# Values moved by DMA, layer 0 sums in PSUM, bias rows by GpSimd, keys of six tiles projected early, last finishes reordered

### What does this kernel compute?

```python
# x, ctx: (128, 64, 128).  H = 16 heads, dh = 8
# layer 0: queries from x, keys and values from ctx; masked *queries* get a constant score
q = relu(x @ Wq + bq); k = relu(ctx @ Wk + bk); v = relu(ctx @ Wv + bv)
a = softmax(where(m, q @ k.T / sqrt(dh), 1e-9))
x = layernorm(a @ v + x)                          # no output projection
# layer 1: self attention on x;  layer 2: queries from x, keys and values from ctx
x = layernorm(x + mha(x, x, sa_w...))             # with biases and an output projection
x = layernorm(x + mha(x, ctx, ca_w...))
x = layernorm(x + relu(x @ ff_w1 + ff_b1) @ ff_w2 + ff_b2)
```

### What does the change do?

- Values of tiles 3 to 23: ScalarE writes them with one instruction into Vn, and four DMAs per tile, issued by SyncE, move them into Vx. Vx has another order: pairs of heads are innermost. The later loads are issued between these DMAs.
- Layer 0's weighed values stay in PSUM (weighed_at) for the residual.
- The bias rows b_v are projected in rounds 2 and 3 into the projection bank, copied by ScalarE and added by GpSimd.
- Keys of tiles 18 to 23 (layer 2, whose keys come from ctx) are projected and copied in rounds 5 to 10.
- ScalarE scales rows for tiles 0 to 17 (before: 0 to 7 and the even ones of 8 to 15).
- The transposes back take 114 of 128 partitions.
- The first tile's keys are taken by VectorE; GpSimd spreads the second half of a tile's keys after the root and shift; the first loads are reordered, and there are four more warm-up matmuls.
- In the FFN the finishes of the last tiles come after the moments of later tiles.

```diff
+MOVED_FROM = 3
+AHEAD = {5: 18, 6: 19, 7: 20, 8: 21, 9: 22, 10: 23}
+NORMS_ON_ACT = G - 6
-B_V_AT = (2, 9)
-B_V_ADDED_AT = (4, 10)
+USED = (HP - 1) * 32 + 2 * VC
+B_V_AT = (2, 3)
+LATER = {3: "1", 4: "2", 6: "x", 8: "w_1", 10: "w_2"}
...
-        Vx = sb("Vx", [P, SLOTS, 2, PAIRS, 2, VC])
+        KT_ahead = sb("KT_ahead", [P, len(AHEAD), P])
+        Vx = sb("Vx", [P, SLOTS, 2, 2, VC, PAIRS])
+        Vn = sb("Vn", [P, 2, 2, VC, PAIRS])
...
+        def weighed_at(g):
+            at = Y_AT if g.layer or g.par == 0 else Y_AT + P
+            return tail_bank[:, at:at + P]
...
         def on_act(n):
-            return n < TILES or n < 2 * TILES and n % 2 == 0
+            return n < NORMS_ON_ACT
...
+            def move_values(g):
+                sp.wait_ge(v_ready, g.n)
+                if g.n >= SLOTS:
+                    sp.wait_ge(pv_done, g.n - SLOTS + 1)
+                for b in range(2):
+                    for e in range(2):
+                        sp.dma_start(Vx[e * S:(e + 1) * S, g.slot, b, e, :, :], Vn[b * S:(b + 1) * S, g.par, e, :, :])\
+                            .then_inc(v_moved[g.par], 16)
...
+            def project_ahead(g):
+                n = ahead_of(g)
+                if n == 0:
+                    pe.wait_ge(w_later_loaded[g.layer - 1], 16)
+                else:
+                    pe.wait_ge(ahead_copied, n)
+                pe.wait_ge(turned_loaded[LOAD_OF[g.tile]], 16)
+                nc.tensor.matmul(ot_bank[:, F_IN_AT:F_IN_AT + P], w_of(g, 0), kv_in(g), start=True, stop=True)\
+                    .then_inc(ahead_projected, 1)
...
             def weigh_values(g):
-                wait_values(pe, max(g.n, 1))
+                if g.n >= MOVED_FROM:
+                    pe.wait_ge(v_moved[g.par], moves(g.n))
+                else:
+                    wait_values(pe, max(g.n, 1))
...
-                                Vx[:, g.slot, b, h * HP + c, :, :], PT[:, g.par, h, c, b * S:(b + 1) * S],
+                                Vx[:, g.slot, b, :, :, h * HP + c], PT[:, g.par, h, c, b * S:(b + 1) * S],
...
-                    last = nc.tensor.transpose(tail_bank[:, h * P:(h + 1) * P], OT[:, g.par, h, :], ident[:, :])
+                    last = nc.tensor.transpose(tail_bank[:, h * P:h * P + USED], OT[0:USED, g.par, h, :],
+                                               ident[0:USED, 0:USED])
...
-                nc.tensor.matmul(score_banks[:, 0, (n + 2) * P:(n + 3) * P], b_v(n + 1).to_broadcast([P, P]),
+                nc.tensor.matmul(proj_bank[:, IN_AT:IN_AT + P], b_v(n + 1).to_broadcast([P, P]),
                                  w_o[:, n, :], start=True, stop=True).then_inc(b_v_projected, 1)
...
+            def take_values_to_move(g):
+                act.wait_ge(projected, g.n + 1)
+                if g.n >= MOVED_FROM + 2:
+                    act.wait_ge(v_moved[g.par], moves(g.n - 2))
+                else:
+                    act.wait_ge(v_ones, 3)
+                nc.scalar.activation(Vn[:, g.par, :, 0:DH, :],
+                                     v_at(g).rearrange("p (c e d) -> p e d c", e=2, d=DH),
+                                     ACT.Relu if g.layer == 0 else ACT.Copy).then_inc(v_ready, 1)
...
                 exponentials(Tile(i), 0)
-                take_values(Tile(i + 2), 0)
-                take_values(Tile(i + 2), 1)
+                take_values_to_move(Tile(i + 2))
                 copy_ot(Tile(i - 1))
+                if i in AHEAD:
+                    take_ahead(Tile(AHEAD[i]))
...
             def normalise(g):
-                nc.vector.tensor_tensor(attn[:, g.par, :, :].rearrange("p (c e) d -> p c e d", e=2),
+                if g.layer:
+                    to = attn[:, g.par, :, :].rearrange("p (c e) d -> p c e d", e=2)
+                else:
+                    to = weighed_at(g).rearrange("p (c e d) -> p c e d", e=2, d=DH)
+                nc.vector.tensor_tensor(to,
                                         outputs()[:, :, :, 0:DH], inv, ALU.mult).then_inc(attn_ready, 1)
...
-            for f in range(4, TILES):
-                f_residual(f)
-                moments(fn, f)
-                mean(fn, f)
-                f_finish(f - 1)
-                f_scale(f)
-            f_finish(LAST_F)
...
+            f_residual(7)
+            moments(fn, 7)
+            mean(fn, 7)
+            f_finish(5)
+            f_scale(6)
+            f_finish(6)
+            f_scale(7)
+            f_finish(7)
```

More of the change, by code:

```diff
@@ L103, in build @@
         tile_of = sb("tile_of", [P, TILES], BF16)
+        b_v_out = sb("b_v_out", [P, ATTN - 1, D])
         lay_bias = sb("lay_bias", [P, P])
@@ L174, in build @@
         b_v_projected = sem("b_v_projected")
+        b_v_copied = sem("b_v_copied")
         shifts_added = sem("shifts_added")
@@ L179, in build @@
         first_queries = sem("first_queries")
+        first_taken = sem("first_taken")
         first_spread = sem("first_spread")
@@ L188, in build @@
         v_by_dve = sem("v_by_dve")
+        v_moved = [sem("v_moved0"), sem("v_moved1")]
+        ahead_projected = sem("ahead_projected")
+        ahead_copied = sem("ahead_copied")
         k_spread = sem("k_spread")
@@ L262, in head_values, with is_ahead, ahead_of @@
         def head_values(g, b, e):
-            return Vx[e * S:(e + 1) * S, g.slot, b, :, e, 0:DH]
+            return Vx[e * S:(e + 1) * S, g.slot, b, e, 0:DH, :].rearrange("p d c -> p c d")
+        def is_ahead(g):
+            return g.n >= min(AHEAD.values())
+        def ahead_of(g):
+            return g.n - min(AHEAD.values())
         def b_k(layer):
@@ L298, in wait_normed, with wait_spread @@
             engine.wait_ge(normed_by_act if on_act(n) else normed_by_dve, count)
+        def wait_spread(engine, n):
+            if n == 0:
+                engine.wait_ge(first_spread, 1)
+            else:
+                engine.wait_ge(k_spread, n)
         def wait_values(engine, n):
@@ L305, in wait_values, with moves @@
                 engine.wait_ge(v_ready, n + 1 - (n > BY_DVE))
+        def moves(n):
+            return 64 * ((n - MOVED_FROM) // 2 + 1)
         def hid_at(f, c):
@@ L336, in load_x, with load_by @@
                     .then_inc(x_loaded[n], 16)
+            def load_by(name):
+                if name == "x":
+                    load_x(1)
+                elif name == "w_1":
+                    sp.dma_start(w_1[:, :], a["weights"][:, W_1:W_2]).then_inc(w_ff_loaded, 16)
+                elif name == "w_2":
+                    sp.dma_start(w_2[:, :, :].rearrange("p c d -> p (c d)"), a["weights"][:, W_2:W_2 + FF])\
+                        .then_inc(w_ff_loaded, 16)
+                else:
+                    load_later(int(name))
+            def move_values(g):
[6 more added lines that the diff above has]
+                            .then_inc(v_moved[g.par], 16)
+            sp.dma_start(first_q[:, :], a["first_q"]).then_inc(first_q_loaded, 16)
             sp.dma_start(mask_i[:, :], a["mask"].rearrange("(t q) -> t q", q=P)).then_inc(mask_loaded, 16)
-            sp.dma_start(first_q[:, :], a["first_q"]).then_inc(first_q_loaded, 16)
             load_turned(0)
@@ L346, in _ @@
                 .then_inc(rows_loaded, 16)
[L347 to L357, removed]
+            for n in range(MOVED_FROM, G):
+                if n in LATER:
+                    sp.wait_ge(scored, n)
+                    load_by(LATER[n])
+                move_values(Tile(n))
             for t in range(TILES):
@@ L386, in project_keys @@
                     wait_values(pe, g.n - 1 if g.n > 3 else 0)
+                if is_ahead(g):
+                    return
                 last = nc.tensor.matmul(k_at(g), w_of(g, 0), kv_in(g), start=True, stop=True)
@@ L420, in score @@
                 pe.wait_ge(q_ready, g.n + 1)
[L421 to L424, removed]
+                wait_spread(pe, g.n)
+                if g.n:
                     pe.wait_ge(shift_ready[0], g.n)
@@ L559, in _ @@
             pe.wait_ge(one_set, 1)
-            warm_up(24)
+            warm_up(28)
             project_keys(Tile(0))
@@ L582, in _ @@
                     turn_inputs(Tile(i + 3))
+                elif i in B_V_AT:
+                    project_b_v(B_V_AT.index(i))
                 project_keys(Tile(i + 2))
@@ L587, in _ @@
                     turn_back(Tile(i - 2))
+                if i in AHEAD:
+                    project_ahead(Tile(AHEAD[i]))
                 if exists(i - 3) and Tile(i - 3).layer:
@@ L653, in copy_inputs, with copy_b_v @@
                                      bias=norm_b(g.layer - 1), scale=norm_g(g.layer - 1)).then_inc(in_copied, 1)
+            def copy_b_v(n):
+                act.wait_ge(b_v_projected, n + 1)
+                nc.scalar.activation(b_v_out[:, n, :], proj_bank[:, IN_AT:IN_AT + P], ACT.Copy).then_inc(b_v_copied, 1)
             def take_keys(g):
-                if g.n == 0:
-                    act.wait_ge(first_keys, 1)
-                elif g.n < 3:
```

(97 more changed lines are left out.)

20 lines of the change are left out of this document (6 added, 14 removed).

### What did one profiled run look like?

One profiled execution on the slowest core, in us unless ns is written; L12 is line 12 of the kernel. 1 busy time (PEld: TensorE's weight loads), 2 busy tenths in 40 slices (PEclk: granted clock), 3 DMA queues, 4 the chain that ended last, 5 costly groups with the idle time before them and its releaser, 6 DMA issues.

```text
span 116.1 us, 4944 instructions; the slowest of 8 cores (113.8 to 116.1 us)
## 1 busy us (share of the span) xinstructions
PE 109.3 (94%) x1796; PEld 89.9 (77%) x1796; DVE 100.2 (86%) x257; ACT 93.0 (80%) x298; POOL 80.4 (69%) x186
## 2 busy tenths in 40 slices
PE   6999999999999999999999999999999999999920
PEld 6768877778766687678987779877788789999920
DVE  5244897999999999999999999999999974977991
ACT  2417788899999999999999999999988867687700
POOL 5206137568888988888789797897887425989661
PEclk9999999999999999999999999999999999999999
DMA  3899320302012030000000000000000000000111
GB/s 82 159 228 228 127 68 9 90 0 73 3 22 77 6 90 6 3 0 6 0 6 0 3 6 6 3 6 0 0 6 3 6 0 6 6 23 23 41 50 45
DMA packets 3977, 4.38 MB, mean 38 GB/s; under 512 B 361, under 2 KB 3314, under 8 KB 3954
## 3 DMA queue, kind: packets, MB, share of 16 engines
q1 hardware_dynamic: 3664, 3.87, 13.0%
q10 hardware_dynamic: 290, 0.21, 0.7%
HBM read 3.55 MB, written 0.52 MB: 35 GB/s over the span
## 4 chain that ended last, share of the span: by engine, by line
PE 59%; DVE 19%; issue 8%; POOL 7%; DMA 3%; POOLq 1%; SPq 0%; DVEq 0%
PE pt_bank L442 14%; PE score_banks L430 10%; PE ot_bank L458 8%; DVE row_max L816 6%; PE proj_bank L410 3%; PE ot_bank L482 3%; PE tail_bank L472 3%; DMA with_w_q<-first_q 3%; PE proj_bank L387 3%; DVE shifted L824 3%; PE tail_bank L491 3%; PE proj_bank L395 3%; DVE a_z L866 2%; POOL f_rstd L1018 2%; PE proj_bank L525 2%
## 5 line engine op out<-in xcount | busy, mean ns | idle before, releaser
L1009 POOL TENSOR_TENSOR Kx<-KT,own_head 128x256 f32<-128x256 f32 x47 | 28.5, 627 | 16.3 <-ACT KT L664 16.0
L816 DVE TENSOR_REDUCE row_max<-score_banks 128x16 f32<-128x1024 f32 x24 | 28.9, 1205 | 5.0 <-PE score_banks L430 4.9
L824 DVE TENSOR_TENSOR shifted<-score_banks,row_max 128x512 f32<-128x512 f32 x48 | 30.9, 686 | 0.8
L692 ACT ACTIVATE PT<-pt_bank 128x512 f32<-128x512 f32 x48 | 29.0, 604 | 1.6 <-PE pt_bank L442 1.2
L442 PE MATMUL pt_bank<-ident,shifted 128*128 128x128 f32 x192 | 29.8, 278 | 0.4
L442 PEld LDWEIGHTS pt_bank<-ident,shifted 128*128 128x128 f32 x192 | 21.6, 141 | 3.0 <-DVE shifted L824 1.8
L683 ACT ACTIVATE Vx<-proj_bank 64x64 f32<-64x64 f32 x88 | 19.6, 223 | 1.1 <-PE proj_bank L414 0.3
L458 PEld LDWEIGHTS ot_bank<-PT,Vx 128*18 128x18 f32 x768 | 11.2, 97 | 8.8 <-issue 8.6
L430 PE MATMUL score_banks<-Kx,QT 32*64 32x256 f32 x384 | 17.0, 409 | 0.2
L458 PE MATMUL ot_bank<-PT,Vx 128*18 128x64 f32 x768 | 15.4, 221 | 0.0
L1018 POOL TENSOR_TENSOR a_rstd<-a_var_eps,neg_half 128x1 f32<-128x1 f32 x24 | 13.6, 567 | 2.0
(11 more groups left out here) (123 smaller groups left out, 217.2 us busy)
## 6 DMA issues: line engine op xcount, KB each, us to landing
wide_rows<-wide SPq DMA_DIRECT2D x1, 704.0 KB, 9.6
xcT<-turned SPq DMA_DIRECT2D x1, 512.0 KB, 7.6
state<-x SPq DMA_DIRECT2D x2, 256.0 KB, 6.5
w<-weights SPq DMA_DIRECT2D x2, 256.0 KB, 2.8
out<-state SPq DMA_DIRECT2D x8, 64.0 KB, 1.6
w_kqv<-weights SPq DMA_DIRECT2D x2, 192.0 KB, 2.5
xcT<-turned SPq DMA_DIRECT2D x1, 256.0 KB, 5.8
with_w_k<-first_k ACTq DMA_DIRECT2D x1, 137.0 KB, 2.7
```

The source lines that it names most:

```text
L692: nc.scalar.activation(PT[:, g.par, h, :, :].rearrange("p c q -> p (c q)"), pt_bank[:, :], ACT.Exp, scale=SCALE).then_inc(pt_ready[h], 1)
L816: nc.vector.tensor_reduce(row_max[:, g.par, :, :].rearrange("p g (r h) -> p (g r) h", h=OWN), every, AX.X, ALU.max).then_inc(max_ready, 1)
L824: nc.vector.tensor_tensor(shifted[:, g.par, h, :, :].rearrange("p (r h) k -> p r h k", h=OWN), scores(h), top.to_broadcast([P, 2, OWN, S]) ...
L1009: last = nc.gpsimd.tensor_tensor(Kx[:, g.par, b, :, :], keys, own, ALU.mult)
```

### How fast was the old version?

| | |
|---|---|
| time, median of 2 runs | 118.64 us (117.3 and 119.99) |
| the profiled execution: its own time, span of its slowest core | 117.87 us, 116.1 us |
| spans of the 8 cores | 113.8 to 116.1 us |
| busy, share of the span: PE, PEld, DVE | 109.3 us 94%, 89.9 us 77%, 100.2 us 86% |
| busy, share of the span: ACT, POOL | 93.0 us 80%, 80.4 us 69% |
| chain that ended last, by engine | PE 59%, DVE 19%, issue 8%, POOL 7%, DMA 3% |
| granted TensorE clock of the cores | 0.987 to 1.0 |

### What was expected?

The prediction took VectorE's chain, with TensorE nearly full, to bound layer 0, and TensorE alone later. Gains of 1.4, 0.9, 0.5 and 0.4 us summed to 3.2 us off 118.64; it forecast 115.2 us, range 112.9 to 118.2.

### What happened to the run time?

Run time went down by 0.69%.

The changed kernel takes 115.65 us (median of 20 runs, 115.42 to 116.97), the kernel before 116.75 us (median of 19 runs, 116.31 to 119.99; the 118.64 us above came from two runs). The ratio is 0.9931, 95% interval 0.9901 to 0.9962: faster by 0.4 to 1.0%, about 0.8 us; the two medians lie 1.1 us apart. Medians here are over all runs, ratios leave out the few runs in which some cores were slow. The profiled execution took 115.4 us.

The account below looks back on a forecast made before the run.

Parts of the forecast that it names:

- The chances: Whole kernel: faster by over 2% 0.58, within 2% 0.30, slower by over 2% 0.12.
- VectorE's addition in layer 0: Layer 0's residual: operand from PSUM cuts 470 ns to about 245, 1.8 us on VectorE's path, counted as 1.4.
- since TensorE follows closely: Layer 0's rounds: TensorE, 19.61 of 20 us full beside VectorE's 19.65, limits the 1.8 us to 1.4.
- Six key projections moved early: Projections leave six later rounds for rounds 5 to 10: 6 x 0.22 = 1.3 us, counted as 0.9.
- the loop from scores to shifts: Six later rounds: VectorE's scores, maxima and shifts stand close behind TensorE, so 1.3 us counts as 0.9.
- The move of the values: Value transfers have about three rounds, over 10 us, to land: no price; ScalarE gets room from the single copy.
- Shorter transposes and bias rows: Transposing 114 rows instead of 128 and moving bias rows away from scores and VectorE: about 0.5 us.
- The deferred finishes: At the end: VectorE waits 1.0 us for f_rstd before its finishes; deferring them fills about 0.4 us.
- The strongest counter-case, slower weight loads: Vx read at stride eight: 10 ns more for each of 768 loads costs TensorE 7.7 us, ending near 123 us.

### Why was the prediction right in direction and too large in size?

The forecast was 115.2 us within 112.9 to 118.2, by a sum of 3.2 us off; taken from 118.64 us that sum gives 115.4, not 115.2. The measured time, 115.65 us, lies in that range, but the gain is about 0.8 us (ratio 0.9931, 0.9901 to 0.9962), a quarter of the forecast. The chances put most on faster by over 2%; it came out within 2%. That the time came so close to 115.2 us is luck: the 118.64 us that the forecast started from was the median of two runs, while 19 runs gave 116.75, and these 1.9 us made up for most of the gain that did not come.

**Main cause of what was measured.** The gain is small because in both places that gained the next bound, 3.48 us a round, stood close below the old one. Two stretches gained: 0.76 us between the scores of tiles 5 and 11, and 0.59 us between those of 16 and 22. With layer 0's sums put back in SBUF 0.45 us of the first was lost, with the early keys put back in their own rounds 0.42 us of the second. Before the change VectorE set the rounds of layer 0: the chain of waits lies on it from one tile's row maxima to the next, 3.62 us (core 5; start, length, what):

```profile
30.14 1.20 DVE row_max L816
...
33.76 1.20 DVE row_max L816
```

After it, in both stretches, a round ended at 3.48 us, and what stopped it there is a loop: the scores of a tile fill four PSUM banks, VectorE takes their maxima (1.22 us) and subtracts them (1.29 us), and only then can the next scores (0.69 us) use the banks. One run took 0.23 us of TensorE work out of a round of layer 0, another took 0.18 us of VectorE work from behind the subtraction; both left 3.48 us as it was. Only a run with maxima over half of the keys, 0.53 us less inside the loop, brought it down, to 3.44 us in layer 0 and 3.37 in layer 2, where another bound begins (in layer 2 probably TensorE's own work; neither was tried). So between the old bounds (3.62 to 3.65 us by VectorE in layer 0, about 3.58 us later, on TensorE by the chain) and the loop there was 0.10 to 0.17 us a round, less than the work that was removed.

**VectorE's addition in layer 0, counted at 1.4 us: too large.** The operation shrank as read, from 470 to 228 ns. But with the sums put back in SBUF alone the stretch from tile 5 to 11 grew by only 0.45 us. The step that failed is 0.22 us in each of eight rounds, of which 1.4 us were counted "since TensorE follows closely". Not TensorE but the loop stood next; and the 470 ns were not the operation's own: in that run it took 0.23 to 0.24 us in the first three rounds, and 0.38 to 0.48 us in the five where it started while GpSimd's addition ran. The rest was a wait for GpSimd. In the kernel before, on core 1, it took 0.45 to 0.62 us in seven of eight rounds, and in each it ended about 0.15 us after the first of GpSimd's two spreads of keys (counted as half of the 1.23 us of both). So the new order of GpSimd's work, which stayed in that run, seems to have taken the wait out of two early rounds by itself.

**Six key projections moved early, counted at 0.9 us: wrong.** They did leave the late rounds: with the keys put back alone, six late rounds took 0.42 us more. The forecast named the loop from scores to shifts as the next bound there, but it stood closer: 0.07 us a round came off, not 0.15. And with the keys put back the rounds from tile 5 to 16 took 0.30 us less. The step that failed is that the early rounds have room on TensorE: most have, the first (3.78 us with the projection, 3.55 without) has not. Nearly nothing remains, and the two times could not be told apart.

**The move of the values, counted at zero: this was missed.** The forecast looked only at the transfers' landing, which indeed cost nothing visible (1.8 us to landing, against some three rounds); it said that ScalarE gets room, and gave that no price. With the old value path (four ScalarE copies a tile straight into Vx, no transfers) and the old places of the norms alone put back, the kernel took 116.78 us, ratio 0.9993 (0.9946 to 1.0040) to the kernel before: the gain was gone. Nearly all of the loss fell between the scores of tiles 7 and 13, before the first norm that VectorE took in that run, so it was the value path's. ScalarE, not on the chain before, then ran without a gap at 3.67 us a round, because the early keys' copies (362 ns each) had come to it in the same rounds. Such a copy holds its sequence for 0.25 us from its start to the next, so without it a round would take about 3.42 us, under the loop's 3.48: an estimate, as no run had the old value path without the early keys. So the 11.7 us taken off ScalarE seem to pay mainly for what else the change puts there. Since the layer 2 rounds stayed at 3.48 us with the norms of tiles 16 and 17 back on VectorE, moving those norms bought nothing that the trace shows.

**Shorter transposes and bias rows, 0.5 us: mostly absent.** Where TensorE sets the round, from tile 11 to 16, the stretch went from 17.88 to 17.83 us (17.76 with the keys put back in their own rounds). The transposes back went from 273 to 261 ns on average, and the weighing, read at the new stride, from 0.57 to 0.59 us a tile, which eats much of it. The bias projections moved rather than vanished: the round from tile 3 to 4 went from 3.49 to 3.66 us, the one from 9 to 10 from 3.74 to 3.48. So perhaps 0.12 us of the first stretch's gain (3.74 against the 3.62 us of the rounds before it, an estimate) is work that went to an earlier stretch.

**The deferred finishes, 0.4 us: too large.** VectorE's wait before its finishes fell from 1.0 to 0.7 us, and the stretch from the last scores to the end from 25.59 to 25.54 us.

**The strongest counter-case, slower weight loads: right in kind, small.** A load of Vx went from 97 to 114 ns, but the 32 that one tile needs stay close together: the weighing grew by 0.02 us a tile, by 0.02 x 24 about 0.5 us, not 7.7. The Trainium skill, "SBUF — State Buffer", section "Specifications (TRN2)", says that SBUF has lines of 16 bytes and that every step to a new line pays. The trace agrees in direction: at a stride of 32 bytes a load took 114 ns instead of 97, and ScalarE's copies into that order 284 instead of 223.

What stays open: the head lost 0.24 us (tile 1's scores at 9.72 instead of 9.48 us) with reordered first loads and a new way for the first keys; six more kernels with this head gave 9.52 to 9.71, so how much of it is real is not known, and no run took it apart. Nor was the move of the values tried without the early keys.

### What carries over to other kernels?

An engine that the trace shows as full may be full only because it waits in step with another: before counting removed work as time, list the loops that pass through a shared buffer, and see how far below the present bound the next one lies. Work moved off an engine that is not on the chain can still be what a change lives on, if the same change sends new work there; price the parts together, engine by engine and round by round. Moving work to an earlier stage is free only in the rounds that another bound already holds.

### What did the runs show of the hardware?

An addition on VectorE of 128x128 floats, both operands in SBUF, took 0.24 us when it started before GpSimd's addition; when it started while that addition (from SBUF) ran, it ended 0.15 us after it and took 0.38 to 0.48 us. In one round it was the other way round: a spread of keys on GpSimd, recorded as starting 0.07 us earlier, took 0.77 us instead of 0.61, and VectorE's addition 0.23. With one operand in PSUM the addition took 228 ns on average. The Trainium skill, "SBUF — State Buffer", section "Who interferes with whom", says that a VectorE instruction with two SBUF inputs contends with a GpSimd instruction that reads SBUF, and calls the ports that they share an exclusive lock. The trace agrees, with those numbers. Four copies of 64x64 blocks on ScalarE in the old order took 223 ns each; one 128x128 copy with the heads transposed in the address pattern took 303 ns. Four transfers of 18 KB per tile from SBUF to SBUF, 84 in all, landed in 1.8 us each (median) beside full engines.
